# Forming one block's keep mask in the stage before, in quarters

## Chip, cores and metric

The kernel runs on one core of one Trainium2 chip. The metric is the device time of one execution in microseconds (us), median of three runs. A core has five engines that run programs of their own and meet at semaphores: TensorE (PE, matmuls), VectorE (DVE), ScalarE (ACT), GpSimd (POOL) and SyncE (SP). The last two mostly issue transfers here.

## The reference, cut to what matters

A graph network with 4096 nodes of 512 features. The first layer is masked attention in 8 heads. The second layer takes, for every node, the mean over its first 64 neighbours of the normalized features, through a linear map, and adds a second linear map of the node itself:

```python
Ab = A > 0
keep = Ab & (jnp.cumsum(Ab.astype(jnp.int32), axis=1) <= neibor_num)   # 64
cnt = keep.sum(axis=1, keepdims=True).astype(X.dtype)
nb_sum = keep.astype(X.dtype) @ X
nb_mean = nb_sum / jnp.maximum(cnt, 1.0)
xj = jax.nn.leaky_relu(nb_mean @ W_nb.T + b_nb)
xi = jax.nn.leaky_relu(X @ W_line.T + b_line)
return xi + jnp.where(cnt > 0, xj, jnp.zeros((), X.dtype))
```

The kernel applies W_nb to X first, so the neighbours' sum is keep times a 4096 x 512 matrix y, held in two parts y_hi and y_lo.

## The kernel before

The 4096 rows are 32 blocks of 128 rows (NB = 32, P = 128). After the attention come two stages with a border between them, at which all engines wait for each other.

The linear stage (`linear`) handles one block per slot. In slot t, VectorE adds x and the attention's output of block t into x1 (L830) and takes its statistics (L833 to L838); for block t-1 it forms scale and shift (L290 to L298, L844); for block t-3 it forms y_lo (L849), adds the bias to lin (L852), applies the leaky ReLU into act_l (L854) and adds it to x1 (L857). ScalarE takes the square root for block t (L868), hn of block t-1 (L873), the copy ht of block t-2 (L879) and y_hi of block t-3 (L884). TensorE transposes hn of block t-2 (L901) and multiplies block t-3 by both weights (L911, sixteen instructions). SP stores block t-4 (L789) and loads x and att of block t+2 (L780, L784), and ahead of its last eight slots loads block 0's mask into mask_0 (L814). Slots 0 to 7 are unrolled, slots 8 to 31 are a loop of eight slots, and three slots follow. In these three ScalarE turns mask_0 into edge_0 in four quarters of 1024 columns (`edges`, L722): 1 where there is an edge, 0 elsewhere.

The last stage (`neighbours`) is a pipeline over the blocks. Per block:

- POOL loads the mask in four transfers (L1079) into one of two halves of the weights' memory, as soon as the block two before it has its keep mask.
- ScalarE makes the edges (four quarters, L722; block 0's are there already).
- VectorE scans the edges along the row (L1013): a running count from -64 that stops rising once it has passed 0. One instruction covers 4096 columns. It takes the total (L1016) and compares scan and mask in two halves (L1021), which gives keep.
- SP transposes each half of keep by DMA into turned (L986).
- ScalarE copies turned in four groups of 1024 columns into keep_t (L1058); copies and edge quarters of different blocks alternate in its program. Copies 1 to 3 of block t-2 stand between the edge quarters of block t, and copy 0 of block t-1 behind them.
- TensorE multiplies each group with y_hi and y_lo (L1100): 16 matmuls of 512 columns, four groups a block.
- VectorE divides, applies bias and leaky ReLU and adds the linear part (L1028 to L1037), and SP writes the block out (L992).

```python
for g in range(NG):
    if has(t - 2) and g > 0:
        copied(t - 2, g)
    if has(t) and not (isinstance(t, int) and t == 0):
        if g == 0:
            act.wait_ge(s_mask[i], 16 * TPB * (p + 1))
            ge(act, s_keep, 2 * t - 2)
        for q in {0: (0, 1), 1: (2,), 2: (3,), 3: ()}[g]:
            edges(act, edge[i], mask[:, i, :], q).then_inc(s_edge, 1)
if has(t - 1):
    copied(t - 1, 0)
```

Of the kernel before, what the change touches and what calls it, by code (L numbers as in the profile page):

```python
# [6 lines left out]
F32 = mybir.dt.float32  # L7
FR = mybir.dt.float32r
BF16 = mybir.dt.bfloat16
# [5 lines left out]
P = 128  # L15
# [688 lines left out]
def aggregate(nc, ctx, x, mask_scr, weights, biases, att_scr, acc_scr, out):  # L704

    y_hi = ctx.enter_context(nc.sbuf_tensor("y_hi", [P, NB, D], FR))
    y_lo = ctx.enter_context(nc.sbuf_tensor("y_lo", [P, NB, D], FR))
    edge_0 = ctx.enter_context(nc.sbuf_tensor("edge_0", [P, N], BF16))
    with ExitStack() as phase:
        linear(nc, phase, x, weights, biases[:, 1, :], att_scr, acc_scr, y_hi, y_lo, mask_scr, edge_0)  # L710
    with ExitStack() as phase:
        neighbours(nc, phase, mask_scr, weights, biases[:, 0, :], acc_scr, y_hi, y_lo, edge_0, out)


EDGES = 4
# [6 lines left out]
    return act.activation(dst[:, cols], mask[:, cols], ACT.Copy, scale=-1.0 / NEG_STORED, bias=1.0)  # L722


def linear(nc, ctx, x, weights, b_line, att_scr, acc_scr, y_hi, y_lo, mask_scr, edge_0):

# [5 lines left out]
    def sem(name):  # L732
# [18 lines left out]
    s_id, s_m0, s_e0, s_x1, s_bn, s_ag, s_var, s_std, s_ln, s_scale, s_h, s_t, s_ht, s_yl, s_yhi, s_ylo, s_lb, s_lk, s_acc = (  # L751
        sem(k) for k in ("id", "m0", "e0", "x1", "bn", "ag", "var", "std", "ln", "scale", "h", "t", "ht", "yl", "yhi",
                         "ylo", "lb", "lk", "acc"))
# [19 lines left out]
    with nc.Block() as block:  # L773
        @block.sync
        def _(sp):
            att_rows = att_scr.rearrange("(h j) p b d -> j b p h d", h=H)
            x_rows = x.rearrange("(t p) c -> t p c", p=P)

            def load_x(t, r):
                sp.dma_start(x1[:, r, :], x_rows[bass.ds(t, 1)].rearrange("o p c -> (o p) c"))\  # L780
                    .then_inc(s_xld[r], 16)

            def load_att(j, b, k):
                sp.dma_start(att[:, k], att_rows[bass.ds(j, 1), b].rearrange("o p h d -> (o p) h d"))\  # L784
                    .then_inc(s_ald[k], 16)

            def store(t, r):
                sp.wait_ge(s_acc, t + 1)
                sp.dma_start(acc_scr[bass.ds(t, 1)].rearrange("o p c -> (o p) c"), x1[:, r, :])\  # L789
                    .then_inc(s_st[r], 16)  # L790

            def slot(p, i):

                t = R * p + i
                if not isinstance(t, int) or t > LAST:
                    store(t - LAST - 1, (i - LAST - 1) % R)
                u, r = t + AHEAD, (i + AHEAD) % R
                if not isinstance(t, int) or R <= u < NB:
                    sp.wait_ge(s_st[r], 16 * (p + (i + AHEAD) // R))
                if not isinstance(t, int) or u < NB:  # L800
                    load_x(u, r)
                    ge(sp, s_x1, u - A + 1)
                    load_att(u >> 1, u % 2 if isinstance(u, int) else r % 2, r % A)
# [12 lines left out]
            for i in range(R):  # L816
                slot(NB // R - 1, i)
            for t in range(NB - LAST - 1, NB):
                store(t, t % R)
            for r in range(R):  # L820
                sp.wait_ge(s_st[r], 16 * (NB // R))

        @block.vector
        def _(dve):
            def slot(t, i):
                if has(t):
                    r, b = i % R, i % 2
                    dve.wait_ge(s_xld[r], 16 * ((t >> 3) + 1))
                    dve.wait_ge(s_ald[i % A], 16 * ((t >> 2) + 1))
# [17 lines left out]
                if has(u):  # L847
# [6 lines left out]
                    dve.scalar_tensor_tensor(act_l[:, b, :], lin[:, b, :], 0.01, lin[:, b, :],  # L854
                                             ALU.mult, ALU.max).then_inc(s_lk, 1)
                    dve.wait_ge(s_lk, u + 1)
                    dve.tensor_tensor(x1[:, r, :], x1[:, r, :], act_l[:, b, :], ALU.add).then_inc(s_acc, 1)  # L857
            for s in (s_ylo, s_lb):
                dve.sem_inc(s, 1)
            slots(dve, slot)  # L860
# [2 lines left out]
        def _(act):  # L863
            def slot(t, i):
# [17 lines left out]
                if has(u):  # L882
                    act.wait_ge(s_yl, u + 1)
                    act.activation(y_hi[:, bass.ds(u, 1), :].rearrange("p o c -> p (o c)"), p_y[:, b, :],  # L884
                                   ACT.Copy).then_inc(s_yhi, 1)
                if not has(t):
                    if t == NB:
                        act.wait_ge(s_m0, 16 * TPB)
                    for g in range(EDGES * (t - NB) // LAST, EDGES * (t - NB + 1) // LAST):
                        edges(act, edge_0, mask_0, g).then_inc(s_e0, 1)  # L890
            slots(act, slot)

        @block.tensor
# [28 lines left out]
                               base=0, pattern=[[-1, P]], channel_multiplier=1).then_inc(s_id, 1)  # L922


def neighbours(nc, ctx, mask_scr, weights, b_nb, acc_scr, y_hi, y_lo, edge_0, out):

# [14 lines left out]
    keep = sb("keep", [P, 2, N], BF16)  # L941
    keep_t = sb("keep_t", [P, 2, G, P], FR)
    total = sb("total", [P, 2, 1])
    count = sb("count", [P, 2, 3])
    some = sb("some", [P, 2, 1])
    acc = sb("acc", [P, 2, D])
# [25 lines left out]
    with nc.Block() as block:  # L972
        @block.sync
        def _(sp):
# [3 lines left out]
            def slot(t, i, p):  # L978
                u = t - 1
                if has(u):  # L980
                    for half in range(2):
                        sp.wait_ge(s_keep, 2 * u + half + 1)
                        passed(sp, s_sp_passed)
                        ge(sp, s_kt, NG * (u - 1) + 2 * half + 2)
                        passed(sp, s_sp_passed)
                        sp.dma_start_transpose(turned[:, half * NB // 2:(half + 1) * NB // 2, :],  # L986
                                               keep[:, 1 - i, half * N // 2:(half + 1) * N // 2])\
                            .then_inc(s_turned[half], 16)
                u = t - 3
                if has(u):  # L990
# [12 lines left out]
        def _(dve):  # L1003
            def slot(t, i, p):
                u, b = t - 1, 1 - i
                if has(u):
                    if isinstance(u, int) and u == 0:
                        dve.wait_ge(s_mask[0], 16 * TPB)
                    dve.wait_ge(s_edge, NG * (u + 1))
                    for half in range(2):  # L1010
                        ge(dve, s_turned[half], 16 * (u - 1))

                    dve.tensor_tensor_scan(keep[:, b, :], edge[b][:, :], edge[b][:, :], -float(KEEP),  # L1013
                                           ALU.add, ALU.min).then_inc(s_seen, 1)
                    dve.wait_ge(s_seen, u + 1)
                    dve.tensor_scalar(total[:, b, :], keep[:, b, N - 1:N], float(KEEP), None, ALU.add)\  # L1016
                        .then_inc(s_tot, 1)
                    dve.wait_ge(s_tot, u + 1)
                    for half in range(2):
                        cols = slice(half * N // 2, (half + 1) * N // 2)  # L1020
                        dve.tensor_tensor(keep[:, b, cols], keep[:, b, cols], mask[:, b, cols], ALU.is_le)\  # L1021
                            .then_inc(s_keep, 1)
                u = t - 3
                if has(u):
# [15 lines left out]
                if has(u):  # L1040
# [5 lines left out]
                    dve.reciprocal(count[:, b, 1:2], count[:, b, 0:1]).then_inc(s_rc, 1)  # L1046
                    dve.wait_ge(s_rc, u + 1)
                    dve.wait_ge(s_ind2, u + 1)
            slots(dve, slot)

        @block.scalar
        def _(act):
# [5 lines left out]
                act.activation(keep_t[:, g % 2], turned[:, g * G:(g + 1) * G, :], ACT.Copy).then_inc(s_kt, 1)  # L1058

            def slot(t, i, p):  # L1060
                for g in range(NG):
                    if has(t - 2) and g > 0:
                        copied(t - 2, g)
                    if has(t) and not (isinstance(t, int) and t == 0):
                        if g == 0:
                            act.wait_ge(s_mask[i], 16 * TPB * (p + 1))
# [9 lines left out]
        def _(pool):  # L1076
# [68 lines left out]
```

## Time and profile before

| | |
|---|---|
| median of three runs | 3485.41 us (3484.53 to 3486.03) |
| profiled execution, its own time | 3487.33 us |
| its span in the trace | 3485.6 us |
| busy over the span | PE 3299.9 us (95%), DVE 2917.6 (84%), ACT 2012.7 (58%), POOL 234.6 (7%) |
| linear stage in the trace | about 2721 to 2985 us |
| last stage in the trace | 2985 to 3485 us |

All times of day below are microseconds from the start of the span. A busy share says how much of a stretch an engine had an instruction in work; what ended an engine's idle time stands in brackets behind a row, as the releaser. The names are those of the program's tensors, out<-in, and L12 is line 12 of the kernel.

### The profile page before, as it was taken

Reading aid. Unit: us, or ns where it says so; the run is one execution under the profiler, and the core shown is the slowest. Engines: PE = TensorE matmul, PEld = TensorE weight load, DVE = VectorE, ACT = ScalarE, POOL = GpSimd, SP = SyncE. Lnnn points to the kernel's source line nnn. Section 1 sums busy time; section 2 is a strip of 40 time slices with the busy share of each in tenths; the row PEclk is TensorE's granted clock in tenths of the full one; section 3 lists DMA queues with packets and bytes.
Section 4 is the critical chain, followed back from the end, with each engine's and each line's share of the span. In section 5 each row is a group of like instructions: output and inputs, shape, how many; then the busy total and the mean of one; then the engine's idle time right before and its main releaser. Section 6 shows DMA issues by size and latency. Waiting matters only on the chain. (4 is left out here: it accounts for less than half of the span.)

```text
span 3485.6 us, 97102 instructions
## 1 busy us (share of the span) xinstructions
PE 3299.9 (95%) x36608; PEld 1725.7 (50%) x36608; DVE 2917.6 (84%) x4665; ACT 2012.7 (58%) x3892; POOL 234.6 (7%) x422
## 2 busy tenths in 40 slices
PE   2799999999999999999999999999999799699999
PEld 1344444444444444444444444444444444488887
DVE  4699988888888888888888888888888566699996
ACT  3466666666666666566666656666666222355553
POOL 1122100000000000000000000000000000111110
PEclk8899999999999999999999999999999899899999
DMA  8899933333433343334334323433332333588885
GB/s 231 216 209 214 246 121 111 137 119 109 140 119 108 117 143 109 108 114 143 109 116 143 111 103 116 143 108 117 119 109 78 90 102 102 122 181 181 181 180 129
DMA packets 312489, 475.07 MB, mean 136 GB/s; under 512 B 184384, under 2 KB 225344, under 8 KB 282688
## 3 DMA queue, kind: packets, MB, share of 16 engines
q1 hardware_dynamic: 280000, 389.61, 35.2%
q0 software_dynamic: 31696, 81.81, 12.0%
q10 hardware_dynamic: 688, 2.10, 0.2%
q8 instruction: 85, 1.39, 0.2%
q14 instruction: 20, 0.16, 0.0%
HBM read 406.32 MB, written 67.11 MB: 136 GB/s over the span
## 5 line engine op out<-in xcount | busy, mean ns | idle before, releaser
L688 DVE CUSTOM_DVE_ANT_0 pr<-ps,mask 128x1024 f32<-128x1024 f32 x1024 | 1238.7, 1223 | 281.2 <-PE ps L370 265.2
L541 ACT ACTIVATE pr<-pr,nmax 128x1024 f32<-128x1024 f32 x1024 | 1168.6, 1142 | 21.3
L370 PE MATMUL ps<-k_st,q_st 64*32 64x512 f32 x16384 | 1138.8, 603 | 22.6 <-issue 12.4
L493 DVE STREAM_TRANSPOSE pr<-pr 128x768 f32<-128x768 f32 x1024 | 938.3, 954 | 2.2 <-ACT pr L541 2.2
L435 PE MATMUL po<-pr,v_st 128*64 128x256 f32 x6144 | 747.7, 386 | 1.5 <-issue 1.5
L535 ACT ACTIVATE nmax<-spread 128x2 f32<-128x2 f32 x512 | 88.2, 172 | 878.9 <-PE spread L389 878.9
L435 PEld LDWEIGHTS po<-pr,v_st 128*64 128x64 f32 x6144 | 407.1, 136 | 232.5 <-issue 66.0
L1100 PE MATMUL p_o<-y_hi,keep_t 128*128 128x512 f32 x1024 | 400.1, 391 | 34.7 <-ACT keep_t L1058 34.7
L1100 PE MATMUL p_o<-y_lo,keep_t 128*128 128x512 f32 x1024 | 399.8, 390 | 0.0
L411 PEld LDWEIGHTS pt<-ident,pr 128*128 128x128 f32 x2048 | 226.2, 146 | 324.1 <-issue 319.9
L411 PE MATMUL pt<-ident,pr 128*128 128x128 f32 x2048 | 334.3, 286 | 0.0
L389 PEld LDWEIGHTS spread<-ident,top 64*32 64x32 f32 x4096 | 112.6, 105 | 434.5 <-issue 429.2
L1013 DVE TENSOR_TENSOR_SCAN keep<-edge 128x4096 bf16<-128x4096 bf16 x32 | 278.1, 8692 | 35.9 <-DMA turned<-keep 15.2
L548 ACT ACTIVATE pt_sb<-pt 128x512 f32<-128x512 f32 x512 | 294.8, 576 | 2.6 <-PE pt L411 2.6
L1058 ACT ACTIVATE keep_t<-turned 128x1024 fp32r<-128x1024 bf16 x128 | 136.0, 1062 | 205.5 <-PE p_o L1100 196.4
L435 PE MATMUL po<-pt_sb,v_st 128*64 128x256 f32 x2048 | 249.5, 386 | 0.0
L370 PEld LDWEIGHTS ps<-k_st,q_st 64*32 64x32 f32 x16384 | 230.4, 105 | 31.6 <-issue 26.3
L1100 PEld LDWEIGHTS p_o<-y_hi,keep_t 128*128 128x128 f32 x1024 | 192.8, 188 | 76.1 <-ACT keep_t L1058 35.9
L911 PE MATMUL pl<-weights,ht 128*128 128x512 f32 x512 | 229.2, 601 | 0.0
L634 POOL TENSOR_TENSOR dsum<-delta,rsum 128x256 f32<-128x256 f32 x128 | 78.8, 616 | 2230.2 <-ACT pr L541 2230.0
L1100 PEld LDWEIGHTS p_o<-y_lo,keep_t 128*128 128x128 f32 x1024 | 193.0, 189 | 39.9
L541 ACT ACTIVATION_READ_ACCUMULATOR pr<-pr,nmax 128x1 f32 x1024 | 190.7, 186 | 0.0
(78 smaller groups left out, 2137.8 us busy)
## 6 DMA issues: line engine op xcount, KB each, us to landing
mask<-mask_scr SPq DMA_DIRECT2D x224, 1024.0 KB, 5.0
weights<-in_adj POOLq DMA_DIRECT2D x128, 256.0 KB, 7.2
mask_scr<-mask SPq DMA_DIRECT2D x64, 512.0 KB, 4.8
weights<-mask_scr POOLq DMA_DIRECT2D x128, 256.0 KB, 6.2
q_st<-q_scr SPq DMA_DIRECT2D x256, 64.0 KB, 4.5
xs<-in_x SPq DMA_DIRECT2D x4, 2048.0 KB, 28.7
q_scr<-qt SPq DMA_DIRECT2D x32, 256.0 KB, 7.4
att_scr<-att_sb SPq DMA_DIRECT2D x128, 64.0 KB, 4.6
```

The costliest lines, as they stand in the source:

```text
L370: last = pe.matmul(ps[QT * r:QT * r + QT, m, half, :], q_st[dims, a, QT * j:QT * j + QT], c.k_st[e][dims, r, :], start=True, stop=True)
L389: last = pe.matmul(spread[QT * r:QT * r + QT, 0:2], top[:, (k - 1) % 2, :], c.ident[0:DH, 0:2], start=True, stop=True)
L411: last = pe.matmul(pt[:, m, y, :], pr[a][:, 2 * w + m, XW + y * P:XW + (y + 1) * P], c.ident[:, :], is_transpose=True, start=True, stop=True)
L435: last = pe.matmul(po[half * DH:(half + 1) * DH, a, 0:ROWS], values[:, BK * w + x + half, :], moving, start=w == 0 and x == 0, stop=w == B ...
L493: dve.transpose(pr[a][:, 2 * w + m, 0:XW], pr[a][:, 2 * w + m, 0:XW]).then_inc(s_xt, 1)
L541: act.activation(pr[a][:, j, :], pr[a][:, j, :], ACT.Exp, bias=nmax[:, (k - 1) % 2, m:m + 1], accum_out=rsum[:, a, j:j + 1]).then_inc(s_ex ...
L548: act.activation(pt_sb[:, a, 2 * w:2 * w + 2, :, :], pt[:, :, :, :], ACT.Copy).then_inc(s_pt, 1)
L688: return dve.tensor_tensor_reduce(out=out, in0=scores, in1=mask, scale=1.0, scalar=LOWEST, op0=ALU.add, op1=ALU.max, accum_out=top)
L911: last = pe.matmul(dst[:, b, :], ht[:, b, k, :], weights[:, n, k, :], start=k == 0, stop=k == KB - 1)
L1013: dve.tensor_tensor_scan(keep[:, b, :], edge[b][:, :], edge[b][:, :], -float(KEEP), ALU.add, ALU.min).then_inc(s_seen, 1)
L1058: act.activation(keep_t[:, g % 2], turned[:, g * G:(g + 1) * G, :], ACT.Copy).then_inc(s_kt, 1)
L1100: last = pe.matmul(p_o[:, i, :], keep_t[:, g % 2, m, :], y[:, G * g + m, :], start=(g == 0 and m == 0 and s == 0), stop=(g == NG - 1 and m ...
```

## The change

Block 0's keep mask and total are formed in the linear stage and handed on in two tensors of their own, keep_0 and total. The four edge quarters of block 0 move from the last three slots to slots 25 to 28, the scan becomes four quarter scans at the end of VectorE's slots 26 to 29, each starting from the last column of the one before, and the two compares stand at the end of slots 30 and 31. Slots 24 to 31 are unrolled. The tensor att has two buffers instead of four, and act_l is dropped. In the last stage the transposes of block 0 can start at once, POOL loads no mask for block 0, and ScalarE makes the first two copies of block 0 ahead of the edges of block 1.

```diff
-    A = 4
+    A = 2
-    act_l = sb("act_l", [P, 2, D])
...
-        with eng.Fori(1, NB // R) as p:
+        with eng.Fori(1, NB // R - 1) as p:
...
-        for i in range(LAST):
-            slot(NB + i, i)
+        for i in range(R + LAST):
+            slot(NB - R + i, i)
...
+                if isinstance(t, int) and NB - 6 <= t < NB - 2:
+                    g = t - (NB - 6)
+                    cols = slice(g * EW, (g + 1) * EW)
+                    dve.wait_ge(s_e0, g + 1)
+                    if g > 0:
+                        dve.wait_ge(s_seen, g)
+                    dve.tensor_tensor_scan(keep_0[:, cols], edge_0[:, cols], edge_0[:, cols],
+                                           keep_0[:, g * EW - 1:g * EW] if g > 0 else -float(KEEP),
+                                           ALU.add, ALU.min).then_inc(s_seen, 1)
+                    if g == EDGES - 1:
+                        dve.wait_ge(s_seen, EDGES)
+                        dve.tensor_scalar(total[:, 0, :], keep_0[:, N - 1:N], float(KEEP), None, ALU.add)\
+                            .then_inc(s_seen, 1)
+                if isinstance(t, int) and NB - 2 <= t < NB:
+                    half = t - (NB - 2)
+                    cols = slice(half * N // 2, (half + 1) * N // 2)
+                    dve.wait_ge(s_seen, EDGES + 1)
+                    dve.tensor_tensor(keep_0[:, cols], keep_0[:, cols], mask_0[:, cols], ALU.is_le).then_inc(s_keep, 1)
...
-                if not has(t):
-                    if t == NB:
+                if isinstance(t, int) and NB - 7 <= t < NB - 3:
+                    if t == NB - 7:
                         act.wait_ge(s_m0, 16 * TPB)
-                    for g in range(EDGES * (t - NB) // LAST, EDGES * (t - NB + 1) // LAST):
-                        edges(act, edge_0, mask_0, g).then_inc(s_e0, 1)
+                    edges(act, edge_0, mask_0, t - (NB - 7)).then_inc(s_e0, 1)
...
-                if has(u):
-                    if isinstance(u, int) and u == 0:
-                        dve.wait_ge(s_mask[0], 16 * TPB)
+                if has(u) and not (isinstance(u, int) and u == 0):
...
+            for signal, times in ((s_seen, 1), (s_tot, 1), (s_keep, 2)):
+                dve.sem_inc(signal, times)
...
+                early = 2 if isinstance(t, int) and t <= 2 else 1
+                if isinstance(t, int) and t == 1:
+                    for g in range(early):
+                        copied(0, g)
                 for g in range(NG):
-                    if has(t - 2) and g > 0:
+                    if has(t - 2) and g >= early:
                         copied(t - 2, g)
...
-                if has(t - 1):
+                if has(t - 1) and not (isinstance(t, int) and t == 1):
                     copied(t - 1, 0)
...
-            for t in range(2):
-                load(t, t)
+            load(1, 1)
```

## Rows read from the trace of the kernel before

**Rows 1.** Windows: busy of each engine (instructions), PE's granted clock, DMA share, GB/s.
```profile
2900.00:2960.00 60.00, 59.69 (x159) 26.56 (x158) 40.29 (x111) 15.88 (x32) 0.00 (x0) 1.00 0.33 92
...
2981.00:2982.00 1.00, 0.00 (x0) 0.00 (x0) 0.97 (x2) 0.92 (x1) 0.00 (x0) 0.87 0.00 0
```

**Rows 2.** Timeline of VectorE, a slot near the loop's end (start, length).
```profile
2951.09 0.69 DVE L849 TENSOR_TENSOR y_lo<-pl,y_hi 128x512 f32 x1 [1.98 <-ACT y_hi L884]
2951.70 0.68 DVE L852 TENSOR_TENSOR lin<-pl,biases 128x512 f32<-128x512 f32 x1
...
2958.69 0.69 DVE L849 TENSOR_TENSOR y_lo<-pl,y_hi 128x512 f32 x1 [1.98 <-ACT y_hi L884]
```

**Rows 3.** Timeline of ScalarE, the last slots of the linear stage.
```profile
2956.74 0.81 ACT L873 ACTIVATE hn<-x,ln 128x512 f32<-128x512 f32 x1 [0.83 <-DVE ln L844]
...
2957.94 0.59 ACT L884 ACTIVATE y_hi<-pl 128x512 f32 x1
2962.51 0.81 ACT L873 ACTIVATE hn<-x,ln 128x512 f32<-128x512 f32 x1 [3.98 <-DVE ln L844]
```

**Rows 4.** Timeline of TensorE, first block and last blocks of the linear stage.
```profile
2735.36 9.04 PE L911 MATMUL pl<-weights,ht 128*128 128x512 f32 x16
...
2958.10 7.12 PE L911 MATMUL pl<-weights,ht 128*128 128x512 f32 x16
...
2965.50 13.90 PE L911 MATMUL pl<-weights,ht 128*128 128x512 f32 x32
```

**Rows 5.** The chain that ended last, in order of time (start, length, what).
```profile
2993.70 8.70 DVE keep L1013
...
3002.43 0.16 DVE total L1016
...
3002.61 2.37 DVE keep L1021 x2
...
3005.59 1.62 POOL weights L1079 x3
...
3016.73 1.11 ACT edge L722 x2
...
3019.73 460.94 PE p_o L1100 x2032
```

**Rows 6.** Timeline of VectorE, first slots of the linear stage.
```profile
2724.80 0.69 DVE L830 TENSOR_TENSOR x<-x,att 128x512 f32<-128x512 f32 x1 [6.60 <-DMA att<-att_scr]
...
2730.58 0.69 DVE L830 TENSOR_TENSOR x<-x,att 128x512 f32<-128x512 f32 x1
...
2760.02 0.69 DVE L849 TENSOR_TENSOR y_lo<-pl,y_hi 128x512 fp32r<-128x512 f32 x1 [1.85 <-ACT y_hi L884]
```

**Rows 7.** Timeline of SP's queue: load of mask_0, first transposes.
```profile
2894.41 1.83 SPq L814 DMA_DIRECT2D mask<-mask_scr  x4
...
3004.00 8.13 SPq L986 DMA_TRANSPOSE turned<-keep  x2
```

**Rows 8.** The tile mask, from 2890 on: landing of mask_0's four transfers.
```profile
DMA to landing us min/median/max: 4.8/5.9/6.7
```

**Rows 9.** DMA issues with us to landing: whole run, near 3004, near 3006.2.
```profile
att<-att_scr SPq DMA_DIRECT2D x32, 256.0 KB, 3.4
...
turned<-keep SPq DMA_TRANSPOSE x1, 7.0
...
turned<-keep SPq DMA_TRANSPOSE x1, 11.9
```

**Rows 10.** Timeline of POOL: loads of masks, last stage.
```profile
2985.84 4.38 POOL L1079 DMA_DIRECT2D weights<-mask_scr  x8 [264.42 <-POOLq L773]
...
3034.59 2.18 POOL L1079 DMA_DIRECT2D weights<-mask_scr  x4 [15.26 <-DVE keep L1021]
```

**Rows 11.** Timeline of ScalarE, last stage.
```profile
2998.25 3.89 ACT L722 ACTIVATE edge<-weights 128x1024 bf16<-128x1024 bf16 x4 [16.32 <-DMA weights<-mask_scr]
...
3043.39 2.00 ACT L722 ACTIVATE edge<-weights 128x1024 bf16<-128x1024 bf16 x2 [0.41 <-DMA weights<-mask_scr]
```

More of the change, by code:

```diff
@@ L708, in aggregate @@
     edge_0 = ctx.enter_context(nc.sbuf_tensor("edge_0", [P, N], BF16))
+    keep_0 = ctx.enter_context(nc.sbuf_tensor("keep_0", [P, N], BF16))
+    total = ctx.enter_context(nc.sbuf_tensor("total", [P, 2, 1], F32))
     with ExitStack() as phase:
-        linear(nc, phase, x, weights, biases[:, 1, :], att_scr, acc_scr, y_hi, y_lo, mask_scr, edge_0)
+        linear(nc, phase, x, weights, biases[:, 1, :], att_scr, acc_scr, y_hi, y_lo, mask_scr, edge_0, keep_0, total)
     with ExitStack() as phase:
-        neighbours(nc, phase, mask_scr, weights, biases[:, 0, :], acc_scr, y_hi, y_lo, edge_0, out)
+        neighbours(nc, phase, mask_scr, weights, biases[:, 0, :], acc_scr, y_hi, y_lo, edge_0, keep_0, total, out)
 EDGES = 4
@@ L722, in edges, with linear @@
     return act.activation(dst[:, cols], mask[:, cols], ACT.Copy, scale=-1.0 / NEG_STORED, bias=1.0)
-def linear(nc, ctx, x, weights, b_line, att_scr, acc_scr, y_hi, y_lo, mask_scr, edge_0):
+def linear(nc, ctx, x, weights, b_line, att_scr, acc_scr, y_hi, y_lo, mask_scr, edge_0, keep_0, total):
     def sb(name, shape, dt=F32):
@@ L747, in linear @@
     lin = sb("lin", [P, 2, D])
-    act_l = sb("act_l", [P, 2, D])
     psums = ctx.enter_context(nc.psum_tensor("pl", [P, 6, D], F32))
     p_t, p_y, p_l = (psums[:, 2 * k:2 * k + 2, :] for k in range(3))
-    s_id, s_m0, s_e0, s_x1, s_bn, s_ag, s_var, s_std, s_ln, s_scale, s_h, s_t, s_ht, s_yl, s_yhi, s_ylo, s_lb, s_lk, s_acc = (
+    s_id, s_m0, s_e0, s_x1, s_bn, s_ag, s_var, s_std, s_ln, s_scale, s_h, s_t, s_ht, s_yl, s_yhi, s_ylo, s_lb, s_lk, s_acc, s_seen, s_keep = (
         sem(k) for k in ("id", "m0", "e0", "x1", "bn", "ag", "var", "std", "ln", "scale", "h", "t", "ht", "yl", "yhi",
-                         "ylo", "lb", "lk", "acc"))
+                         "ylo", "lb", "lk", "acc", "seen", "keep"))
     s_xld = [sem(f"xld{b}") for b in range(R)]
@@ L802, in slot @@
                     ge(sp, s_x1, u - A + 1)
-                    load_att(u >> 1, u % 2 if isinstance(u, int) else r % 2, r % A)
+                    load_att(u >> 1, r % 2, r % A)
             for i in range(AHEAD):
@@ L853, in slot @@
                     dve.wait_ge(s_lb, u + 2)
-                    dve.scalar_tensor_tensor(act_l[:, b, :], lin[:, b, :], 0.01, lin[:, b, :],
+                    dve.scalar_tensor_tensor(lin[:, b, :], lin[:, b, :], 0.01, lin[:, b, :],
                                              ALU.mult, ALU.max).then_inc(s_lk, 1)
                     dve.wait_ge(s_lk, u + 1)
-                    dve.tensor_tensor(x1[:, r, :], x1[:, r, :], act_l[:, b, :], ALU.add).then_inc(s_acc, 1)
+                    dve.tensor_tensor(x1[:, r, :], x1[:, r, :], lin[:, b, :], ALU.add).then_inc(s_acc, 1)
+                if isinstance(t, int) and NB - 6 <= t < NB - 2:
[16 more added lines that the diff above has]
+                    dve.tensor_tensor(keep_0[:, cols], keep_0[:, cols], mask_0[:, cols], ALU.is_le).then_inc(s_keep, 1)
             for s in (s_ylo, s_lb):
@@ L922, in _, with neighbours @@
                                base=0, pattern=[[-1, P]], channel_multiplier=1).then_inc(s_id, 1)
-def neighbours(nc, ctx, mask_scr, weights, b_nb, acc_scr, y_hi, y_lo, edge_0, out):
+def neighbours(nc, ctx, mask_scr, weights, b_nb, acc_scr, y_hi, y_lo, edge_0, keep_0, total, out):
     def sb(name, shape, dt=F32):
@@ L940, in neighbours @@
     edge = [edge_0, sb("edge_1", [P, N], BF16)]
-    keep = sb("keep", [P, 2, N], BF16)
+    keep = [keep_0, sb("keep_1", [P, N], BF16)]
     keep_t = sb("keep_t", [P, 2, G, P], FR)
-    total = sb("total", [P, 2, 1])
     count = sb("count", [P, 2, 3])
@@ L986, in slot @@
                         sp.dma_start_transpose(turned[:, half * NB // 2:(half + 1) * NB // 2, :],
-                                               keep[:, 1 - i, half * N // 2:(half + 1) * N // 2])\
+                                               keep[1 - i][:, half * N // 2:(half + 1) * N // 2])\
                             .then_inc(s_turned[half], 16)
@@ L1011, in slot @@
                         ge(dve, s_turned[half], 16 * (u - 1))
-                    dve.tensor_tensor_scan(keep[:, b, :], edge[b][:, :], edge[b][:, :], -float(KEEP),
+                    dve.tensor_tensor_scan(keep[b][:, :], edge[b][:, :], edge[b][:, :], -float(KEEP),
                                            ALU.add, ALU.min).then_inc(s_seen, 1)
                     dve.wait_ge(s_seen, u + 1)
-                    dve.tensor_scalar(total[:, b, :], keep[:, b, N - 1:N], float(KEEP), None, ALU.add)\
+                    dve.tensor_scalar(total[:, b, :], keep[b][:, N - 1:N], float(KEEP), None, ALU.add)\
                         .then_inc(s_tot, 1)
@@ L1020, in slot @@
                         cols = slice(half * N // 2, (half + 1) * N // 2)
-                        dve.tensor_tensor(keep[:, b, cols], keep[:, b, cols], mask[:, b, cols], ALU.is_le)\
+                        dve.tensor_tensor(keep[b][:, cols], keep[b][:, cols], mask[:, b, cols], ALU.is_le)\
                             .then_inc(s_keep, 1)
@@ L1065, in slot @@
                         if g == 0:
-                            act.wait_ge(s_mask[i], 16 * TPB * (p + 1))
+                            act.wait_ge(s_mask[i], 16 * TPB * (p + i))
                             ge(act, s_keep, 2 * t - 2)
```

2 lines of the change are left out of this document (1 added, 1 removed).

## The prediction

> **What bounds the kernel now.** I read the windows first, then the timelines of VectorE (DVE), ScalarE (ACT) and TensorE (PE) in the linear stage, then the chain of work that ended last, and last the queues and the landings of transfers around the border between the linear stage and the last one. Blocks are numbered 0 to 31; (u, g) is group g of block u, 16 matmuls on PE; a slot t of the linear stage is the pass in which block t is loaded.
>
> The linear stage seems to be PE's: it is busy 59.69 of 60 us, VectorE 40.29 [rows 1]. The timelines say otherwise. VectorE runs from y_lo of block t-3 through the x1 sum of block t+1 and the scale of block t, then idles 1.98 us until y_hi is there; the next y_lo starts 7.60 us after the last [rows 2]. ScalarE starts hn when VectorE's scale is done, and y_hi follows 1.20 us later, in order behind hn [rows 3]. PE takes a block's matmuls in 7.12 us when data are there [rows 4], with its transposes some 7.3 a slot at most once they overlap. So the 7.60 us is a ring: 5.6 us on VectorE, then hn to y_hi on ScalarE, then VectorE again. VectorE's idle time is the time in which its own result comes round, and nothing that stands behind y_lo can be done in it.
>
> In the last stage the chain says what starts PE: block 0's mask lands (2993.7), scan, total, two compares (done at 3002.61 + 2.37 = 3004.98), the load of block 2's mask, two edge quarters, a copy, and at 3019.73 PE takes (0, 1). From there 2032 matmuls, 127 groups, run in 460.94 us without a gap, 3.63 us a group [rows 5]. The end of the kernel is therefore the end of PE's last pause, plus the groups that are left at 3.63 us, plus a tail that stays.
>
> **What the change adds to the linear stage.** The scan of 4096 columns takes 8.70 us, the small instruction total 0.16 [rows 5]. With 0.15 of that as fixed, a quarter is (8.70 - 0.15) / 4 + 0.15 = 2.29 us. An instruction without a dependence starts 0.08 before the one ahead ends (0.69 long, 0.61 apart [rows 2]), so each quarter adds 2.21 to its slot. No row shows a quarter: without a fixed cost it adds 2.1, with another 0.1 for its waits and its start value 2.4. I take 2.21, from the row of the same instruction. The four stand at the end of slots 26 to 29, ahead of the next x1 sum: inside the ring. That is 8.84. Total, and its wait for the scan, add 0.19. A compare is half of 2.37 [rows 5], 1.14 with the overlap; the first, at the end of slot 30, is in the ring too. The second, at the end of slot 31, delays block 31's hn, but this ends at 2963.32 and PE is busy with block 29 until 2965.22 [rows 3, 4]; I price it at nothing, 0.8 if that cover is thinner than it looks.
>
> Slots 24 to 31 leave the loop. In an unrolled slot the idle time ahead of y_lo is 1.85 us [rows 6], in the loop 1.98 [rows 2]: 0.13 less, times eight, -1.0.
>
> The four edge quarters move to slots 25 to 28. They follow y_hi, and ScalarE has nothing to do until VectorE's next chain, over 4 us on; at about 1 us each they are hidden. They need mask_0: its four transfers keep their place, are issued from 2894.41 to 2896.24 [rows 7] and land within 6.7 us [rows 8], by 2903; slot 25's y_lo is six turns of the ring before 2958.69 [rows 2], at 2913, and the first quarter is due only then. Were mask_0 late, block 26's square root and hn would stand behind the quarter; each scan needs a quarter made one slot earlier. With two buffers for att, the load of block t+2 waits for block t's sum. In the steady state that is 15 us ahead of its use. At the start the load for block 2 moves to 2725.5; with the usual 3.4 us [rows 9] it lands at 2728.9, and the sum that needs it starts at 2730.58 [rows 6]: nothing, or 0.4 if it is slow. Updating lin in place instead of act_l changes no instruction's length.
>
> Sum: 8.84 + 0.19 + 1.14 - 1.0 = +9.2 us (8.4 to 11 with these bounds).
>
> **What it takes from the last stage.** Gone from the chain are the load of block 0's mask, its scan and its compares. Times here are on the old axis, before the 9.2 is added. SP issues block 0's transposes at once, about 2985.5; POOL loads block 1's mask from 2985.84 [rows 10] and block 2's right behind it. ScalarE's order is now: copies (0, 0) and (0, 1), four edges of block 1, three of block 2, copy (0, 2), an edge, copies (0, 3) and (1, 0), two edges of block 3, copy (1, 1). PE starts block 0 near 2993.6 but soon runs dry, since block 1 is scanned only when ScalarE has made its edges.
>
> Those edges need the mask. Alone a load took 2993.70 - 2985.84 = 7.86 us; beside the first transposes 3016.73 - 3005.59 = 11.14 [rows 5, 10]. Both transposes now stand just ahead of it, so I take 10.2, nearer that row: 2996.0. The two copies ahead of the edges end at 2985.5 + 7.0 [rows 9] + 2.1 = 2994.6, which is the floor. Four edges take 3.89 [rows 11]: block 1's scan starts at 2999.9 (2998.5 to 3000.9). Its compares end 11.28 us later, as block 0's did (2993.70 to 3004.98): 3011.2.
>
> Then the old pause comes back one block later. Copy (1, 1) stands behind edges of block 3, which wait for block 3's mask, which POOL loads only after block 1's compares. At block 0 this stretch took 3019.73 - 3004.98 = 14.75. A later load is quicker, 8.80 from its issue at 3034.59 to the edges at 3043.39 [rows 10, 11]; with 0.61 to the issue and 3.00 from edges to PE [rows 5] the stretch is 12.4. I take the middle, 13.6: (1, 1) starts at 3024.8 (3022.2 to 3026.9). Then 123 groups are left, not 127. Against before: 3024.8 - 3019.73 - 4 x 3.63 = -9.45 us. Group (1, 0), even at half clock, is over by then, and block 2's scan follows directly on block 1's, so I see no later wait.
>
> **Sum.** +9.17 - 9.45 = -0.3 us. The profiled execution took 3487.33 us, 1.73 more than its span; by this it would be 3487.0. The median of the runs, 3485.41, lies 1.9 below that execution, and I carry the difference over: 3485.1. The bounds together give -3.7 to +4.
>
> **Rivals.**
> VectorE's idle time absorbs the scans (6 in 100). It idles a third of the stage [rows 1]. Then a quarter adds only 2.21 - 1.98 and a compare nothing: growth 0.1, sum -9.4, 3476.0. Against it: the idle time ends with y_hi, which VectorE's own work starts.
>
> The lead is kept (6 in 100): PE starts block 0 at 2993.6 + 9.2 = 3002.8, where it would have had its first copy at 3004.0 + 7.0 + 1.1 = 3012.1 [rows 7, 9], and is never shorter of data than before: 9.3 less, 3476.1. Against it: ScalarE's order; block 1 can't be scanned before 2998.5.
>
> PE loses its clock (14 in 100). The linear stage's last matmul ends at 2979.40, and within 2981 to 2982 the granted clock left its upper level [rows 1, 4]; sixteen matmuls that began at the lower one took 9.04 us where 7.12 is usual [rows 4]. A long pause ahead of (1, 1) would so cost about 2.0: 3487.1. The pauses of 2.2 us in slots 26 to 29 would hide it. The Trainium skill (TensorE: Matmul & The Clock Gate, "HAM oscillation — how this bites in real kernels") warns of kernels in which every burst after a wait for data starts at half clock; by that the sum would be 2 us worse. For pauses as short as the one ahead of 3019.73 the trace does not bear it out: the 127 groups that follow keep full pace from the start.
>
> Slower (12 in 100): block 1's mask gets the DMA engines only after both transposes. The second of these, issued near 3006.2, took 11.9 us to land [rows 9], 14.1 after the first's issue [rows 7]. 2985.5 + 14.1, plus 4.6 for a load (2998.25 less 2993.70 [rows 5, 11]), is 3004.2, 8.2 later than taken: +7.9, 3493.3. From a landing at 3003.3 on the kernel is slower by over 0.2%. Against it: block 2's load landed at 3016.7, before that second transpose. The Trainium skill (DMA: Bandwidth & Descriptors, "Queues, rings and completion order") says that a DMA engine takes turns between its queues packet by packet, so a load shares with a transpose and doesn't stand behind it; that pair of landings agrees, and by that rule 2997 is the late end.
>
> **How the numbers follow.** My forecast has 62 in 100. About 0.2%, 7 us, is what a measurement of this kernel can tell from no change. Forecast and clock lie within it, 76 in 100; the first two rivals are faster, 12; the late mask is slower, 12. The range takes the bounds of the sum, 3481.7 to 3489.4, a little more below, and above them the clock and nearly all of the late mask: 3480 to 3493.
>
> **What would show it.** Right: y_lo to y_lo of 9.7 us in slots 27 to 30 (each holds the quarter ahead of it) and about 8.6 in the next; the last y_lo of the linear stage some 9 us later; quarter scans of 2.2 to 2.4 us; PE's first matmul of the last stage near 3003, pauses ahead of (1, 0) and (1, 1), the second ended by a copy behind edges, and (1, 1) near 3034. Wrong: y_lo to y_lo staying near 7.6, PE never pausing after its first group, or block 1's scan starting after 3012.

## The result and the profile after

The changed kernel takes 3509.66 us (median) where the kernel before takes 3486.82 beside it: the ratio is 1.0058, 95% interval 1.0045 to 1.0071. It is slower, and outside the range. The profiled execution took 3510.89 us with a span of 3509.2; before it was 3487.33 and 3485.6. So 23.6 us are to be found.

VectorE's timeline of the changed kernel, two slots with a quarter scan (start, length, operation, idle time ahead of it and its releaser), answers to [rows 2]:

```profile
2939.01 0.69 DVE L850 TENSOR_TENSOR y_lo<-pl,y_hi 128x512 fp32r<-128x512 f32 x1 [1.85 <-ACT y_hi L903]
...
2941.67 2.34 DVE L865 TENSOR_TENSOR_SCAN keep<-edge,keep 128x1024 bf16<-128x1024 bf16 x1
...
2948.72 0.69 DVE L850 TENSOR_TENSOR y_lo<-pl,y_hi 128x512 fp32r<-128x512 f32 x1 [1.85 <-ACT y_hi L903]
...
2951.38 2.35 DVE L865 TENSOR_TENSOR_SCAN keep<-edge,keep 128x1024 bf16<-128x1024 bf16 x1
2953.76 0.15 DVE L870 TENSOR_SCALAR total<-keep 128x1 f32<-128x1 bf16 x1
...
2958.67 0.69 DVE L850 TENSOR_TENSOR y_lo<-pl,y_hi 128x512 fp32r<-128x512 f32 x1 [1.85 <-ACT y_hi L903]
...
2988.95 0.69 DVE L850 TENSOR_TENSOR y_lo<-pl,y_hi 128x512 fp32r<-128x512 f32 x1 [4.13 <-ACT y_hi L903]
```

From y_lo to y_lo it is 9.71 and 9.95 us. In these slots the idle time ahead of y_lo stays at 1.85 us however much stands behind y_lo: it is the ring, not spare time. The last y_lo starts at 2988.95; in the kernel before it was

```profile
2980.06 0.69 DVE L849 TENSOR_TENSOR y_lo<-pl,y_hi 128x512 fp32r<-128x512 f32 x1 [4.12 <-ACT y_hi L884]
```

The linear stage ends 8.9 us later. From its first y_lo to its last it takes 244.30 us where it took 234.99, so it grew by 9.3; its first y_lo came 0.4 us earlier in this execution.

The chain that ended last in the changed kernel, from the border on (start, length, what), answers to [rows 5]:

```profile
2994.60 11.53 DMA turned<-keep
...
3008.15 3.80 ACT edge L724 x4
...
3012.08 8.70 DVE keep L1028
...
3020.99 2.37 DVE keep L1036 x2
...
3025.60 11.29 DMA weights<-mask_scr
...
3039.91 14.15 PE p_o L1120 x48
...
3055.23 14.43 DMA turned<-keep
...
3070.88 433.35 PE p_o L1120 x1856
```

TensorE's timeline in the same stretch has these starts after idle time:

```profile
3007.26 0.79 PE L1120 MATMUL p_o<-y_hi,keep_t 128*128 128x512 f32 x1 [18.98 <-ACT keep_t L1075]
...
3030.23 0.79 PE L1120 MATMUL p_o<-y_hi,keep_t 128*128 128x512 f32 x1 [5.78 <-ACT keep_t L1075]
...
3039.91 0.79 PE L1120 MATMUL p_o<-y_hi,keep_t 128*128 128x512 f32 x1 [3.27 <-ACT keep_t L1075]
...
3070.88 0.50 PE L1120 MATMUL p_o<-y_hi,keep_t 128*128 128x512 f32 x1 [1.90 <-ACT keep_t L1075]
```

The last row of the chain holds the largest part. 433.35 / 1856 is 0.2335 us a matmul; before, it was 460.94 / 2032 = 0.2268 [rows 5]. The same matmuls are 3% apart in pace, and the granted clock is 1.00 in both kernels from 3150 to 3250. In one stretch in the middle of the last stage, 3150 to 3250, TensorE's groups (times, ns of one as min/median/max) are in the kernel before

```profile
L1100 PE MATMUL p_o<-y_lo,keep_t x222: 388/389/390, 3149.8 to 3250.0; 128*128 128x512 f32 x111
L1100 PE MATMUL p_o<-y_hi,keep_t x221: 388/390/390, 3150.0 to 3249.7; 128*128 128x512 f32 x111
```

and in the changed one

```profile
L1120 PE MATMUL p_o<-y_lo,keep_t x216: 395/395/395, 3149.6 to 3249.9; 128*128 128x512 f32 x108
L1120 PE MATMUL p_o<-y_hi,keep_t x215: 396/396/396, 3149.8 to 3249.7; 128*128 128x512 f32 x108
```

443 matmuls in 100 us against 431, with those counted that only reach into the stretch. The bill, each row against the kernel before, on the axis less the 8.9 us:

| | us |
|---|---|
| linear stage ends later | +8.9 |
| (1, 1) at 3039.91 - 8.9 = 3031.0, four groups of 3.63 more done than at (0, 1) before: 3031.0 - 3019.73 - 14.5 | -3.2 |
| 48 matmuls from there in 14.15 where 48 x 0.2333 = 11.20 | +2.95 |
| pause ahead of block 3 | +1.9 |
| 1968 matmuls at 0.2333 to 0.2335 instead of 0.2268 | +13 |
| sum (23.6 measured) | +23.5 |

The clock in the third row is seen in windows of the changed kernel (stretch, us, PE busy, granted clock, DMA share, GB/s):

```profile
3037.00:3038.00 1.00, 0.00 (x0) 1.00 1.34 212
...
3040.00:3041.00 1.00, 1.00 (x3) 0.50 1.00 197
...
3046.00:3047.00 1.00, 1.00 (x6) 1.00 0.00 0
```

After a burst of 16 matmuls and a pause of 3.27 us, (1, 1) starts at 1.2 GHz and is back at 2.4 by 3046: fourteen matmuls 0.43 us apart. In the kernel before a pause of 1.95 us, also behind a burst of 16, had kept the upper level:

```profile
3019.73 0.50 PE L1100 MATMUL p_o<-y_hi,keep_t 128*128 128x512 f32 x1 [1.95 <-ACT keep_t L1058]
```

The length of the pause alone does not tell what comes: in after_256, a run below, (1, 1) follows a pause of 4.03 us, starts at 2.4 GHz, falls to 1.2 about 1 us later and is back after some eight matmuls.

### The profile page after: what moved, and what is told of

It is laid out like the page before. It is cut to its first block and busy times, and to the rows that moved or that the text cites. A ratio compares the mean times of both kernels' runs of the same rounds, so it can differ in the third digit from the quotient of the medians.

```text
span 3509.2 us, 97023 instructions
## 1 busy us (share of the span) xinstructions
PE 3322.4 (95%) x36608; PEld 1729.7 (49%) x36608; DVE 2918.1 (83%) x4668; ACT 2011.1 (57%) x3892; POOL 233.2 (7%) x418
## 5 line engine op out<-in xcount | busy, mean ns | idle before, releaser
L1120 PE MATMUL p_o<-y_hi,keep_t 128*128 128x512 f32 x1024 | 410.3, 401 | 29.9 <-ACT keep_t L1075 29.9
L1120 PE MATMUL p_o<-y_lo,keep_t 128*128 128x512 f32 x1024 | 408.5, 399 | 0.0
L1028 DVE TENSOR_TENSOR_SCAN keep<-edge 128x4096 bf16<-128x4096 bf16 x31 | 269.4, 8691 | 56.9 <-ACT edge L724 55.1
```

The costliest lines, as they stand in the source:

```text
L1028: dve.tensor_tensor_scan(keep[b][:, :], edge[b][:, :], edge[b][:, :], -float(KEEP), ALU.add, ALU.min).then_inc(s_seen, 1)
L1120: last = pe.matmul(p_o[:, i, :], keep_t[:, g % 2, m, :], y[:, G * g + m, :], start=(g == 0 and m == 0 and s == 0), stop=(g == NG - 1 and m ...
```

## The experiments: what sets the pace of the last stage

Between the two kernels nothing that TensorE runs in the last stage differs, but tensors moved. Ahead of keep_t stood y_hi and y_lo (65,536 bytes a partition each), edge_0 and turned and edge_1 (8,192 each) and keep (16,384): keep_t began 172,032 bytes, 21 x 8,192, behind y_hi. In the changed kernel keep_0 and keep_1 take the room of keep, and total, 8 bytes counted here as taking up 32, has moved from behind keep_t to between it and y_hi. These distances are worked out from the sizes in the program; no trace prints an address. The first runs put unused bytes at one place or another.

**before_fill** and **before_keep_t** are the kernel before with 32 bytes behind edge_0, or just ahead of keep_t:

```diff
+    ctx.enter_context(nc.sbuf_tensor("fill", [P, 8], F32))   # before_fill: aggregate, behind edge_0
+    sb("fill", [P, 8])                                       # before_keep_t: neighbours, ahead of keep_t
```

> The kernel before, with nothing changed but 32 unused bytes behind edge_0, so x1, turned, edge_1, keep and keep_t all lie 32 bytes further. Place: 0.2335 us a matmul, 13.7 us slower, about 3500 us. Order: 0.2268 us, no change, 3486 us.

> The kernel before, with 32 unused bytes ahead of keep_t alone. If it is the place of the weights that TensorE loads, the pace falls to 0.2335 us and the time rises by the whole 13.7 us; if it is the tiles that transfers read and write, nothing changes here. The order rival expects no change.

**before_turned** and **before_turned_128** shift turned, edge_1 and keep by 32 bytes and keep_t by 64 or 128:

```diff
+    sb("fill", [P, 8])       # ahead of turned
...
+    sb("fill_2", [P, 8])     # ahead of keep_t; [P, 24] in before_turned_128
```

> The kernel before, with 32 unused bytes ahead of turned and 32 more ahead of keep_t: turned, edge_1 and keep lie 32 bytes off a multiple of 64, keep_t on one. If the place of keep_t is the cause, the pace stays 0.2268 us and the time 3486 us. If it is the place of the tiles that the transposes read and write, the pace or the landings of the transposes get worse, by up to 14 us.

> The kernel before with 32 unused bytes ahead of turned and 96 ahead of keep_t: turned, edge_1 and keep are 32 bytes off, keep_t is on a multiple of 128. If keep_t's place alone matters: 0.2268 us a matmul, 3486 us, no change. If the place of the transposes' tiles matters too: some us slower, with later landings of the transposes.

**after_fill** and **after_128** are the changed kernel with 32 or 96 unused bytes behind total, keep_t 64 or 128 bytes off its old place:

```diff
     total = ctx.enter_context(nc.sbuf_tensor("total", [P, 2, 1], F32))
+    ctx.enter_context(nc.sbuf_tensor("fill", [P, 8], F32))   # [P, 24] in after_128
```

> The changed kernel with 32 unused bytes behind total, so that all tiles of the last stage start 64 bytes after the place of total and not 32. Theory (place): in the changed kernel keep_t and turned start 32 bytes off a multiple of 64 and that alone slows TensorE from 0.2268 to 0.2335 us a matmul. It expects 0.2268 again, 2048 x 0.0067 = 13.7 us back, 3496 us, and perhaps the block 0 transposes landing in 7 us and not 11.5. Rival (order): the pace is lower because transfers and copies now lie differently beside the matmuls; it expects 0.2335 and 3509 us still.

> The changed kernel with 96 unused bytes behind total, so that turned and keep_t start on a multiple of 128 bytes, as in the kernel before. Theory (place of keep_t by 128): all four kernels with 0.2335 us a matmul so far have keep_t 32 or 64 bytes off a multiple of 128; the one with 0.2268 has it on one. Expected: 0.2268 us, 13.7 us less than the changed kernel, about 3496 us, so 9 to 10 above the kernel before: 8.9 from the linear stage and the rest from the border. Rival: it is not the place of keep_t by itself but how it lies to y_hi and y_lo; 0.2335 us and 3509 us stay.

All six have the slower pace (table below). In before_keep_t nothing of the change is left, only 32 bytes ahead of keep_t and the small tensors behind it:

```profile
L1101 PE MATMUL p_o<-y_lo,keep_t x216: 396/396/396, 3149.6 to 3250.0; 128*128 128x512 f32 x108
L1101 PE MATMUL p_o<-y_hi,keep_t x215: 395/395/395, 3149.9 to 3249.7; 128*128 128x512 f32 x108
```

So the rival of a changed order of transfers and copies fell. That keep_t on a multiple of 64 would be enough fell with after_fill and before_turned, and a multiple of 128 with after_128 and before_turned_128. Two theories were left: the place of keep_t by itself (or mere luck of the old layout), or its place against y_hi and y_lo. **after_total_first** and **after_256** tell them apart:

```diff
+    total = ctx.enter_context(nc.sbuf_tensor("total", [P, 2, 1], F32))   # after_total_first
     y_hi = ctx.enter_context(nc.sbuf_tensor("y_hi", [P, NB, D], FR))
...
     total = ctx.enter_context(nc.sbuf_tensor("total", [P, 2, 1], F32))   # stays here in after_256
+    ctx.enter_context(nc.sbuf_tensor("fill", [P, 56], F32))              # after_256
```

> The changed kernel with total put ahead of y_hi, so that y_hi, y_lo and everything behind them move by 32 bytes together: keep_t lies again 172,032 bytes behind y_hi, as in the kernel before, but not at the old address. Relative-place theory (the pace of the last stage depends on where keep_t lies against y_hi and y_lo): one matmul each 0.2267 us instead of 0.2333 from (0,1) on, about 13 us off the changed kernel's 3509, so 3495 to 3498, ratio to the kernel before about 1.003. Absolute-place theory (it needs keep_t at an address of the kernel before, 128 behind a multiple of 256), and the theory that the kernel before only happens to fall into a fast rhythm that any disturbance ends: 0.2333 again, 3505 to 3512, ratio 1.005 to 1.007.

> The changed kernel with 224 unused bytes behind total, so that keep_t lies 256 bytes behind its place in the kernel before: the same remainder to 256, both against y_hi and absolutely, but not to 8192. If only the remainder to 256 (or less) counts: 0.2267 us a matmul and 3495 to 3498, ratio about 1.003. If the whole distance of 172,032 bytes, the remainder to a larger number, or chance counts: 0.2333 and 3505 to 3512.

Each ratio in the table is against runs of the kernel before taken beside that kernel, whose medians lie between 3483.98 and 3486.82 us; kernels are best compared by their ratios.

| kernel | keep_t to y_hi, less 172,032 | matmuls, 3150 to 3250 | median us | ratio to before (95%) |
|---|---|---|---|---|
| before | 0 | 443 | 3485.57 | 1 |
| before_fill | 32 | 430 | 3498.67 | 1.0042 (1.0027 to 1.0057) |
| before_keep_t | 32 | 431 | 3499.70 | 1.0038 (1.0025 to 1.0050) |
| before_turned | 64 | 430 | 3498.33 | 1.0034 (1.0021 to 1.0046) |
| before_turned_128 | 128 | 430 | 3498.90 | 1.0036 (1.0023 to 1.0049) |
| after | 32 | 431 | 3509.66 | 1.0058 (1.0045 to 1.0071) |
| after_fill | 64 | 430 | 3504.22 | 1.0048 (1.0033 to 1.0063) |
| after_128 | 128 | 432 | 3506.12 | 1.0062 (1.0047 to 1.0076) |
| after_total_first | 0 | 442 | 3493.47 | 1.0026 (1.0016 to 1.0036) |
| after_256 | 256 | 443 | 3491.92 | 1.0021 (1.0011 to 1.0031) |

The relative place it is. In after_total_first keep_t lies at the very address that it has in the changed kernel, 32 bytes behind its old one; y_hi and y_lo moved along, and the pace is back. Of what moved along with keep_t, the matmuls of the stage read only these two; which of them counts, no run separates. Its stretch in the middle, and the end of its chain:

```profile
L1120 PE MATMUL p_o<-y_lo,keep_t x221: 389/389/389, 3149.8 to 3249.6; 128*128 128x512 f32 x111
L1120 PE MATMUL p_o<-y_hi,keep_t x221: 389/389/389, 3150.1 to 3249.8; 128*128 128x512 f32 x111
```

```profile
3035.88 13.98 PE p_o L1120 x48
...
3067.38 421.04 PE p_o L1120 x1856
```

421.04 / 1856 = 0.2269. And 256 bytes off is as good as none: the remainder of the distance to 256 fits every place tried (0 and 256 fast; 32, 64 and 128 slow). The six kernels of the next section fit too, with 443 matmuls where the distance is the old one and 430 and 432 where it is 128 more. Why 256, and what meets what in the memory, no run shows.

## The experiments: the ring and the border

**after_128_in_wait** is after_128 with VectorE's quarter scan, total and compare moved from the end of the slot to between the scale of block t-1 and y_lo of block t-3:

```diff
                     dve.scalar_tensor_tensor(shift, mv[:, b, 0:1], -1.0, rstd, ALU.mult, ALU.mult)
+                if isinstance(t, int) and NB - 6 <= t < NB - 2:
...
+                if isinstance(t, int) and NB - 2 <= t < NB:
...
                 u, r, b = t - LAST, (i - LAST) % R, (i - LAST) % 2
                 if has(u):
                     dve.wait_ge(s_yhi, u + 1)
```

> after_128 with the quarter scans, total and the compares moved within VectorE's slot, from its end to the place between scale and y_lo, where VectorE waits 1.85 us for y_hi. Ring theory: only what is longer than the wait is added, 4 x (2.35 - 1.85) or so, and the compares cost nothing; the linear stage grows by about 1 us and not 8.9, and the time falls by about 8, to 3488 us. Rival (VectorE's work costs its length wherever it stands): the stage grows by 8.9 as before, 3496 us.

3495.45 us, ratio 1.0025 (1.0015 to 1.0035): 10.7 us under after_128. That the rival had named 3496 is chance: both figures of the expectation had counted on after_128 at 3496, and it came at 3506.12. The scan now lies in the time in which hn, the transposes' copy and y_hi go round, and y_lo follows it without idle time:

```profile
2929.49 0.16 DVE L846 SCALAR_TENSOR_TENSOR ln<-mv,ln 128x1 f32<-128x1 f32 x1
2929.57 2.35 DVE L854 TENSOR_TENSOR_SCAN keep<-edge,keep 128x1024 bf16<-128x1024 bf16 x1
2931.84 0.67 DVE L869 TENSOR_TENSOR y_lo<-pl,y_hi 128x512 fp32r<-128x512 f32 x1
```

From y_lo to y_lo it is 7.46 to 7.96 us, and from the stage's first y_lo to its last 235.26 us, where after_128 has 244.16 and the kernel before 234.99. VectorE's idle time could hold nearly all of the work, only on the other side of y_lo. **in_wait_total_first** has this order and total ahead of y_hi:

> The changed kernel with the quarter scans, total and compares ahead of y_lo in VectorE's slot, and total ahead of y_hi. Both causes gone by the relative-place theory: the linear stage ends about 9.5 us earlier than in the changed kernel and the last stage runs at 0.2267 us a matmul, so about 3482 to 3485, ratio 0.998 to 1.0 to the kernel before. If the place does not bring the pace back: 0.2333, 3494 to 3497, ratio 1.002 to 1.0035, as with the same order and total behind keep_0 (3495.45).

3483.14 us, ratio 0.9995 (0.9986 to 1.0004). With both causes gone the loss is gone. What is left of the gain at the border is small: in the trace (1, 1) starts 49.69 us after the last y_lo, where (0, 1) started 39.67 after it in the kernel before, which is 4.5 us less when four groups of 3.63 are counted off. Over the runs the interval still holds 1, no change.

**after_128_load_late** and **loads_held** ask why the first transposes land so late. The first lets GpSimd's load of block 2 wait for both of them, the second (on after_total_first) the loads of blocks 1 and 2:

```diff
+            for half in range(2):
+                pool.wait_ge(s_turned[half], 16)
             load(1, 1)           # loads_held; in after_128_load_late the wait stands ahead of load(2, 0)
```

> after_128 with one more wait on POOL: the load of block 2's mask starts when both transposes of block 0 have landed. If the first transpose took 11.5 us and not 7 because two loads of 1 MB were issued beside it, it lands some 4 us earlier, block 1's scan starts 2 to 4 us earlier, and the time falls by up to 4 us, to 3492 us. If block 1's load alone holds it up, nothing changes, 3496 us; if block 2's mask then comes late for ScalarE's order, it is slower.

> The changed kernel with total ahead of y_hi, and GpSimd holds the mask loads of blocks 1 and 2 back until both transposes of block 0 have landed. If block 1's load is what stretches the transposes: from their issue to the first copy 7 us or less instead of 11.6, the first group of matmuls 4 to 5 us earlier against the end of the linear stage; block 1's edges, which need the held load, come later instead, and the time is 1 to 5 us over that of the same kernel without the hold (3493.5). If the transposes take this long by themselves here: 11 us or more to the first copy again, and the time 9 us or more over it.

Without block 2's load the first copy starts 10.95 us after the transposes' issue instead of 11.40, and the time is 3503.03 us, ratio 1.0055 (1.0041 to 1.0069): little. Without block 1's as well, timelines of SP, ScalarE and GpSimd in loads_held:

```profile
2990.59 4.51 SPq L1003 DMA_TRANSPOSE turned<-keep  x2
```
```profile
2995.18 2.00 ACT L1075 ACTIVATE keep_t<-turned 128x1024 fp32r<-128x1024 bf16 x2 [10.27 <-DMA turned<-keep]
3006.58 3.89 ACT L724 ACTIVATE edge<-weights 128x1024 bf16<-128x1024 bf16 x4 [9.40 <-DMA weights<-mask_scr]
```
```profile
2998.15 4.48 POOL L1100 DMA_DIRECT2D weights<-mask_scr  x8 [280.34 <-DMA turned<-keep]
```

Without loads beside them the two transposes land 4.6 and 4.8 us after their issues; in the changed kernel, beside the loads, they take 11.5 and 13.7. So the loads stretch the transposes. Block 1's edges start 8.4 us after its load is issued. The time, 3492.29 us, ratio 1.0021 (1.0009 to 1.0033), is that of after_total_first within the intervals: I had expected 1 to 5 us more.

**in_wait_copy** and **in_wait_edges_first** change ScalarE's order on top of in_wait_total_first: copy (1, 1) ahead of block 3's edges, and then block 1's edges ahead of copies (0, 0) and (0, 1):

```diff
+                if isinstance(t, int) and t == 3:
+                    early = 2
+                    copied(1, 1)
                 for g in range(NG):
...
-                if isinstance(t, int) and t == 1:      # in_wait_edges_first: this moves behind the loop over g
-                    for g in range(early):
-                        copied(0, g)
```

> As in_wait_total_first, and ScalarE copies the second quarter of block 1's turned mask ahead of block 3's first edges instead of behind them. Theory that (1,1) waits because its copy stands behind edges that wait for block 3's mask: the pause ahead of (1,1) (3.27 us in the changed kernel) goes or shrinks below 1 us, TensorE keeps its full clock there, and the time is 3 to 6 us under in_wait_total_first. Rival: the pause only moves to (1,2), whose copy still stands behind the same edges, or the pause is set by the transposes of block 1: within 1.5 us of in_wait_total_first.

> As in_wait_copy, and in the first slot of ScalarE block 1's four edges go ahead of block 0's two copies. If block 1's mask has landed before the transposes, its edges and with them the scan of block 1 come up to 4 us earlier against the transposes' issue (17.2 us there), and the time is 1 to 4 us under in_wait_copy (3479.6). If the mask lands only with the transposes, the edges start no earlier than 2 us before, the copies stand 4 us later, and the time is within 1.5 us of in_wait_copy or up to 3 us over it.

in_wait_copy takes 3479.60 us, ratio 0.9982 (0.9973 to 0.9992), 3.5 under in_wait_total_first; the two intervals overlap. TensorE's starts after idle time there, first those of in_wait_total_first and then its own:

```profile
3019.55 0.79 PE L1120 MATMUL p_o<-y_hi,keep_t 128*128 128x512 f32 x1 [6.61 <-ACT keep_t L1075]
...
3027.80 0.50 PE L1120 MATMUL p_o<-y_hi,keep_t 128*128 128x512 f32 x1 [2.31 <-ACT keep_t L1075]
```
```profile
3017.84 0.79 PE L1123 MATMUL p_o<-y_hi,keep_t 128*128 128x512 f32 x1 [7.25 <-ACT keep_t L1075]
...
3027.37 0.50 PE L1123 MATMUL p_o<-y_hi,keep_t 128*128 128x512 f32 x1 [0.39 <-ACT keep_t L1075]
```

The pause ahead of (1, 1) is gone and only 0.39 us of it is left one group on: the copy's place behind the edges made it. That is 1.9 us of the 3.6 between the two spans; another 1.8 lie ahead of the first transposes' issue (2983.76 and 2981.99) and have nothing to do with the copy. in_wait_edges_first takes 3477.59 us, ratio 0.9974 (0.9963 to 0.9984), the lowest median of all kernels run here, in an interval that overlaps in_wait_copy's. Its first edges on ScalarE, and the scan behind them on VectorE:

```profile
2993.63 3.89 ACT L724 ACTIVATE edge<-weights 128x1024 bf16<-128x1024 bf16 x4 [17.82 <-DMA weights<-mask_scr]
2997.43 1.99 ACT L1075 ACTIVATE keep_t<-turned 128x1024 fp32r<-128x1024 bf16 x2
```
```profile
2997.66 8.69 DVE L1028 TENSOR_TENSOR_SCAN keep<-edge 128x4096 bf16<-128x4096 bf16 x1 [15.89 <-ACT edge L724]
```

The transposes are issued at 2981.49 and the load at 2981.61. The edges begin 12.0 us after the load, and the first transpose lands 11.8 us after its issue: the mask is no earlier than it. The scan gains only 1.1 us (16.2 after the transposes' issue, 17.2 in in_wait_copy), and (1, 2) starts 44.8 us after that issue in place of 45.4. The span is 1.5 us shorter than in in_wait_copy, 0.5 of it ahead of the transposes' issue. The median, 2.0 under in_wait_copy's, lies in the range of the first case of the expectation; the landing is that of the second.

## Why the prediction was wrong, step by step

**The linear stage: right.** +9.2 was forecast (8.4 to 11; the terms given for the low end add up to 8.7), and the stage grew by 9.3 and ended 8.9 later. The quarters took 2.28 to 2.35 us (2.29 was forecast), y_lo to y_lo is 9.66 to 9.95 us in the slots with a quarter (9.7) and 8.77 after the first compare (8.6). The rival that VectorE's idle time takes the scans failed for the reason given, and after_128_in_wait shows it from the other side.

**"Then 123 groups are left" at 3.63 us: the step that failed.** The sum took the pace of the kernel before as given. A group took 16 x 0.2333 = 3.73 us, and over the stage that makes 13 of the 23.9 us between the forecast of -0.3 and the measured +23.6. The prediction put the new tensors at nothing; it did not ask whether the pace hangs on where keep_t stands against y_hi and y_lo. Nothing in the program asks for the old place, which was fast by luck of the sizes. before_keep_t, in which nothing but this differs, is slower by 0.38% already. It was not the only step that failed: after_total_first, at the old pace, takes 3493.47 us, still just above the range of 3480 to 3493, and the rest is in the steps that follow. The Trainium skill (SBUF — State Buffer, "A bandwidth-pool intuition that's wrong (but worth ruling out)") gives TensorE one read port for the moving operand and a second, independent one for weight loads. Here the weight loads read keep_t and the moving operand is y_hi or y_lo. Taken by itself, the statement gives no reason for keep_t's distance to y_hi to matter; 0.2268 against 0.2333 us says that it does here, and the measurement decides.

**The border: right in kind, mis-sized.** Its terms, on the old axis: the first transpose was taken at 7.0 us, from a row in which a load came 1.6 us behind it, and took 11.5 with the loads beside it. So the copies, the floor, ended at 3008.15 - 8.9 = 2999.3 and not 2994.6, and block 1's scan began at 3003.2, outside 2998.5 to 3000.9. In the trace this is 3012.08, just past the 3012 that the prediction had named as a sign of being wrong. The stretch from its compares (3023.37) to (1, 1) is 16.54 us, where 12.4 to 14.75 was allowed: block 3's load took 11.29 us more after three of its four issues, beside block 1's transposes, which were issued at 3022.38. With both, (1, 1) comes at 3031.0 and not 3024.8: 6.2 us lost of the 9.45. The order was as described, and in_wait_copy shows that copy (1, 1)'s place made the pause. The Trainium skill's rule on turns between queues (DMA: Bandwidth & Descriptors, "Queues, rings and completion order") agrees with loads_held: transposes and load share, and each stretches the other. The first transpose takes 11.5 us beside the loads and 4.6 without; block 1's edges start 12.0 us after its load's issue beside the transposes (in_wait_edges_first) and 8.4 behind them. The forecast cited the rule and yet kept the transpose at 7.0.

**The clock: a rival that came.** (1, 1) started at half clock and cost 2.95 us; the rival said 2.0 and had 14 in 100. Alone it would have left the time inside the range.

**"I see no later wait" was wrong by 1.9 us.** Block 3's transposes were issued at 3055.23, 0.4 us behind a load, and the first landed after 14.43 us; TensorE waited 1.90 for it. The size changes from kernel to kernel: the wait is 5.61 us in after_fill's trace, and there is none in after_256's.

**The rival for slower** had the right sign, but not the mechanism that came: it had block 1's mask land only behind both transposes. In in_wait_edges_first the mask is there by 2993.6, beside the first transpose (2993.3) and ahead of the second (2999.5). The pace was in none of the cases.

## What to carry to other kernels

An allocation is part of a change: when a tensor is put ahead of others, work out the distance between the operands that one engine reads together, and keep it, or run the old kernel with only the shift. Where an engine's idle time is the time in which its own result comes round, only work put ahead of the instruction that waits can fill it. When a step moves to a new neighbour on the transfer engines, price both transfers as shared, and look for the copy that stands behind a wait it doesn't need.

## What the runs showed of the hardware

TensorE's pace on back-to-back 128x512 matmuls, with a weight load for each, was 0.2268 us in before with keep_t 172,032 bytes behind y_hi, and 443 matmuls in 100 us with 172,288 bytes in after_256; it was about 0.233 with 32, 64 or 128 bytes more than 172,032. In all of them the granted clock was 1.00, the level of 2.4 GHz, from 3150 to 3250. The two transposes of block 0 landed 4.6 and 4.8 us after their issues with no mask load beside them (loads_held) and after 11.5 and 13.7 with two loads issued at the same time (after); the first of block 3 landed after 14.4, issued 0.4 us behind a load (after).
